# Decoder of two layers on one core: first loads reordered, a weight rounded in batch 0, banded operands zeroed and normalised inside the linear stage

## The chip, the cores and the metric

The kernel runs on one core of one Trainium2 chip. Its engines have instruction streams of their own: TensorE (PE, matmuls and transposes into PSUM), VectorE (DVE), ScalarE (ACT), GpSimd (POOL), and SyncE (SP), which here only issues DMAs. They meet at semaphores. The metric is the device time of one execution in microseconds, lower is better.

## What is computed

x is 8 batches of 256 tokens with 512 channels, all float32. Every block is residual on a layer norm of x:

```
layer 0: x += causal attention(LN x)   16 heads of 32, ALiBi, then W_o
         x += wkv recurrence(k = LN x, v = ctx)   over 256 steps, per channel
         x += qdq8(LN x) @ qdq8(weight).T         fp8 (e4m3) rounding per block of 128
layer 1: x += banded attention(LN x)   32 heads of 16, window of 8, then proj + bias
         x += cross attention(LN x, ctx)   weights wq and wp rounded to int8 per row
         x += routed mixture of experts(LN x)     8 experts, top 2
```

In qdq8 a block of 128 numbers is divided by (its largest magnitude / 448), rounded to float8_e4m3, and multiplied back. The feed-forward weight (512 x 512, `w_ffn`) goes through this once, the normalised x for each batch.

## The kernel before

x (`X`) stays in SBUF throughout. The program is a row of stages: causal attention with the wkv recurrence woven in, the linear (fp8) stage, the banded stage, the cross stage, the routing and the experts. Every engine runs the stages in the same order, and `stage_over(eng, n)` makes each wait until the residuals of stage n are all in `X`. W (24576 words per partition) and scr (15360) are shared out by hand with `area(tile, start, ...)`, so a buffer can be written only once what stood in the same words has been read.

**The start (L2586 to L2702).** SP issues constants, `w_ffn`, the first batch of x, `w_qkv0`, two small columns (decay, first), the rest of x, `w_o0`, `w_q`, `w_p`, bias rows and the first ctx. `dve_prep` (L2001) casts two constants, waits for `w_ffn` and rounds it in place with `through_fp8` (L1110); `pe_prep` (L2041) transposes it in 16 blocks into four PSUM banks; ACT copies these to `Wf` (`act_take_weights`, L2056), then takes the exponential of decay. DVE waits for that exponential (`dve_wkv_start`, L592), takes the statistics of batch 0 (`ln_stats`, L538), POOL does three Newton steps for 1/sqrt (`ln_newton`, L550), DVE normalises (`ln_apply`, L562). PE waits for `w_qkv0` and starts the causal stage with the turn (transpose, L697) of normalised x.

**The causal stage.** A batch has 8 steps; an Attention object writes out, per step, PE's list: transposes of the probabilities of two steps ago (`T0`, `T1`), scores (`S`), values of three steps ago (`V`), and between them the projections q, k, v (L691), the turns of x and the output projection for this or the next batch, each in one of three PSUM banks. A bank is filled by PE and freed by the engine that copies it out: ACT the x, k and T0, DVE the q, v and T1. PE waits for the bank to be free. DVE's list (`order`, L974) holds the maxima of each step's scores (L906), those copies, the statistics and the normalising of the next batch (steps 1 and 3), the recurrence of earlier batches, and in the first two batches the rounding of `w_q` and `w_p` to int8, in the places that `PREP_AT` (L972) gives; it is put behind the maxima of its step and ahead of the copies of that step.
The tail of the stage (584 to 636) is the recurrence of the last two batches: scans, products and reciprocals on DVE (L628 to L654), exponentials on ACT, three products on POOL (L660, L663, L668).

**The linear stage.** First PE transposes the int8 weights and ACT copies them out (L2047, L2067); POOL writes a small tile of zeros and issues from it the DMA that clears the expert rows in DRAM (L2639 to L2643). Then `over_steps` runs steps 0 to 9, two batches deep: normalise batch s, block maxima and scales, ACT multiplies, DVE rounds in four instructions (`fp8_round`), ACT multiplies back, PE turns (L2153) and projects (L2161), DVE adds (L2102) two steps later. In step s DVE also takes the statistics of batch s + 1; POOL's Newton steps follow them. SP issues `w_qkv1`, `w_kv` and 32 pieces of `w_p1` at the stage's start.

**The banded stage's start.** DVE takes statistics of batch 0, POOL does Newton (L1385) and then sets five buffers to zero (L1387): `QBD` (8192 words per partition), `bKT` (1088), `VW` (4096), `PB[0]` and `PB[1]` (512 each). PE and ACT wait for `zero_keys` (L1221, L1273) before their first instruction of the stage.

## Time and profile before

| | |
|---|---|
| median of 3 runs | 2482.28 us (2481.39 to 2487.75) |
| profiled execution | 2487.05 us, span 2485.2 us, granted TensorE clock 0.924 |
| PE busy | 87% |
| DVE, ACT, POOL busy | 70%, 49%, 27% |
| chain that ended last | PE 78%, DVE 9%, POOL 4%, ACT 3%, issue 3% |
| causal stage with its tail | until 636 us |
| linear stage | 636 to 740 us |
| PE without work | 740 to 758.6 us |

The span is one execution; times in it are counted from its start. The chain is followed back from the last instruction, at each step to what released it. The table's stage borders are read from the timeline. A clock of 1.00 in the profile is 2.4 GHz, 0.50 is 1.2 GHz.

### The profile page before, as it was taken

The numbers are of one execution on the slowest core, as the hardware profiler recorded it, in microseconds if no ns is written. First come the engines' busy times: TensorE is split into PE (matmuls) and PEld (weight loads), VectorE is DVE, ScalarE is ACT, GpSimd is POOL, SyncE is SP. The second block draws the span as 40 slices with busy tenths as digits, with TensorE's granted clock in tenths as the row PEclk, the third lists the DMA queues.
The fourth block names the chain that finished last, engine by engine and source line by source line (L and its number), as shares of the span: only waits on it lengthen the run. The fifth ranks groups of instructions, "written<-read, shape, count | busy, mean of one in ns | idle before, by whom it ended". The sixth has DMA issues, their size and how long they took to land.

```text
span 2485.2 us, 35474 instructions
## 1 busy us (share of the span) xinstructions
PE 2173.9 (87%) x11480; PEld 1677.5 (67%) x11480; DVE 1746.6 (70%) x2715; ACT 1217.8 (49%) x2246; POOL 676.3 (27%) x892
## 2 busy tenths in 40 slices
PE   5999999993577999999769999981599999999997
PEld 3666666652235877788547888871488888888885
DVE  3467777778763666665556777532499999999996
ACT  2444444441443333344223344222488888888884
POOL 1021112112333011010121212113235555555452
PEclk9999999996698999999889999855799999999998
DMA  5000000000600000000053343207213332233110
GB/s 217 1 1 9 8 8 8 2 8 16 268 1 13 13 12 12 13 16 15 16 98 82 84 89 75 47 18 330 86 39 136 146 138 82 105 140 136 45 42 9
DMA packets 85465, 160.65 MB, mean 65 GB/s; under 512 B 39482, under 2 KB 64314, under 8 KB 81152
## 3 DMA queue, kind: packets, MB, share of 16 engines
q1 hardware_dynamic: 68448, 113.75, 14.7%
q0 software_dynamic: 11312, 35.55, 4.0%
q10 hardware_dynamic: 5616, 10.23, 1.4%
q8 instruction: 49, 0.80, 0.1%
q14 instruction: 40, 0.33, 0.0%
HBM read 98.51 MB, written 33.18 MB: 53 GB/s over the span
## 4 chain that ended last, share of the span: by engine, by line
PE 78%; DVE 9%; POOL 4%; ACT 3%; issue 3%; DMA 1%; SPq 1%; DVEq 0%; ACTq 0%; POOLq 0%; PEldq 0%
PE ps L691 23%; PE ps L2411 8%; PE ps L2413 8%; PE ps L2412 8%; PE ps L1141 4%; PE ps L1460 4%; PE ps L767 3%; PE ps L741 3%; PE ps L1163 2%; PE ps L697 2%; PE ps L1444 1%; PE ps L727 1%; PE ps L2406 1%; POOL sorted_rows L2295 1%; PE ps L1152 1%
## 5 line engine op out<-in xcount | busy, mean ns | idle before, releaser
L2525 DVE TENSOR_TENSOR ring<-W,ring 128x1024 fp32r<-128x1024 f32 x390 | 468.6, 1248 | 30.6 <-ACT ring_last L2485 19.4
L2485 ACT CAST ring<-W 128x1024 fp32r x390 | 397.7, 1052 | 124.3 <-PE ps L2413 115.4
L691 PE MATMUL ps<-scr,W 128*128 128x256 f32 (+1 forms) x1408 | 333.4, 381 | 9.7 <-DVEq L1800 2.6
L691 PEld LDWEIGHTS ps<-scr,W 128*128 128x128 f32 (+1 forms) x1408 | 248.6, 186 | 45.7 <-issue 4.2
L691 PE MATMUL ps<-W,scr 128*128 128x512 f32 x512 | 246.4, 626 | 8.2 <-DVEq L1808 4.8
L2411 PE MATMUL ps<-ring,rows_turned 128*128 128x512 f32 x546 | 217.0, 397 | 6.4 <-DVE ring L2525 6.4
L2413 PE MATMUL ps<-ring,rows_turned 128*128 128x512 f32 x546 | 214.5, 393 | 0.0
L2412 PE MATMUL ps<-ring,rows_turned 128*128 128x512 f32 x546 | 214.3, 393 | 0.0
L2569 POOL TENSOR_SCALAR scr<-scr,cst 128x512 f32<-128x512 f32 x38 | 135.4, 3563 | 198.9 <-ACT scr L2468 198.7
L554 POOL TENSOR_TENSOR small<-small 128x2 f32<-128x2 f32 x120 | 35.3, 294 | 560.2 <-DVE small L547 554.0
L691 PEld LDWEIGHTS ps<-W,scr 128*128 128x128 f32 x512 | 97.7, 200 | 111.4 <-issue 99.6
L855 ACT ACTIVATE scr<-ps,small 128x128 f32<-128x128 f32 (+1 forms) x256 | 104.1, 419 | 121.1 <-DVE small L906 120.9
L1237 ACT COPY scr<-ps 128x512 f32<-128x512 f32 x64 | 37.4, 585 | 219.8 <-PE ps L1152 219.8
L1141 PEld LDWEIGHTS ps<-scr,W 128*128 128x128 f32 x1024 | 122.6, 192 | 3.3
L2411 PEld LDWEIGHTS ps<-ring,rows_turned 128*128 128x128 f32 x546 | 103.5, 189 | 27.8 <-issue 7.0
L1141 PE MATMUL ps<-scr,W 128*128 128x48 f32 x1024 | 120.4, 271 | 0.0
L1460 PE MATMUL ps<-W 128*128 128x33 f32 x768 | 119.3, 289 | 0.0
L2413 PEld LDWEIGHTS ps<-ring,rows_turned 128*128 128x128 f32 x546 | 103.2, 189 | 21.7
L2412 PEld LDWEIGHTS ps<-ring,rows_turned 128*128 128x128 f32 x546 | 103.4, 189 | 20.7
L1251 ACT ACTIVATE W<-ps,cst 128x256 f32<-128x256 f32 x256 | 96.7, 492 | 38.8 <-PE ps L691 38.8
L1460 PEld LDWEIGHTS ps<-W 128*128 128x128 f32 x768 | 111.1, 212 | 0.4
L2571 POOL TENSOR_TENSOR cst<-cst,scr 128x512 f32<-128x512 f32 x38 | 104.1, 2739 | 11.2 <-DMA cst<-out_x,cst 8.4
(303 smaller groups left out, 4693.1 us busy)
## 6 DMA issues: line engine op xcount, KB each, us to landing
W<-in_w SPq DMA_DIRECT2D x16, 2048.0 KB, 12.1
W<-in_wo SPq DMA_DIRECT2D x8, 2048.0 KB, 17.4
sorted_rows<-scr POOLq DMA_DIRECT2D x1, 10062.0 KB, 43.6
rowb<-sorted_rows ACTq DMA_DIRECT2D x39, 256.0 KB, 2.7
query_rows<-q_high SPq DMA_DIRECT2D x64, 128.0 KB, 3.0
key_rows<-k_high SPq DMA_DIRECT2D x64, 128.0 KB, 3.2
W<-in_w_qkv SPq DMA_DIRECT2D x2, 3072.0 KB, 12.6
W<-in_ctx_t SPq DMA_DIRECT2D x8, 512.0 KB, 3.8
```

The costliest lines, as they stand in the source:

```text
L691: last = pe.matmul(o, w(k), x(k), start=(k == 0), stop=(k == KT_D - 1))
L855: last = act.activation(PR[:, u % 2, h, 0:nk], scores_at(st, u)[:, h // 2, h % 2, :], ACT.Exp, bias=negmax[:, u % 2, h:h + 1], accum_out=r ...
L1141: last = pe.matmul(o[:, b * WIDE:(b + 1) * WIDE], QBD[:, g * NBLK + b, :, :].rearrange("p h q -> p (h q)"), bKT[:, j, BLK * b:BLK * b + WI ...
L1251: last = act.activation(QBD[:, (2 * n + h // 4) * NBLK:(2 * n + h // 4 + 1) * NBLK, h % 4, :], o[:, 0:T].rearrange("p (b q) -> p b q", b=N ...
L1460: last = pe.matmul(ps[:, 6 + j // 2, c:c + DH0 + 1], cPT[:, k, 4 * j + h, t * P:(t + 1) * P], cV[par][k][:, 4 * j + h, :], start=(k == 0), ...
L2411: pe.matmul(o, x[0], w[0], start=start, stop=False)
L2412: pe.matmul(o, x[1], w[0], start=False, stop=False)
L2413: return pe.matmul(o, x[0], w[1], start=False, stop=stop)
L2485: act.copy(ring[slot][:, 0, :], chunk_of_weights(off[c >= UPS], c)).then_inc(ex["chunk_high"], 1)
L2525: dve.tensor_tensor(ring[slot][:, 1, :], chunk_of_weights(off[c >= UPS], c), ring[slot][:, 0, :].bitcast(F32), ALU.subtract).then_inc(ex[" ...
L2569: ch.done(pool.tensor_scalar(YS, YS, gate_of[:, i:i + 1], None, ALU.mult))
L2571: ch.done(pool.tensor_tensor(XR, XR, YS, ALU.add))
```

## The change

- SP's order at the start is constants, first batch of x, `w_qkv0`, decay and first, `w_o0`, `w_ffn`, rest of x, then as before. In the linear stage SP issues `w_qkv1`, waits until PE has transposed the rounded feed-forward weight, then issues `w_kv` and the pieces of `w_p1`.
- The fp8 rounding of `w_ffn` is cut in four parts, placed in batch 0 of the causal stage at steps 1 to 4 (`PREP_AT`). Its transposes and copies to `Wf` stand at the start of the linear stage, ahead of those of the int8 weights. `dve_wkv_start` follows the normalising of batch 0.
- POOL sets `QBD` to zero behind its causal work; `bKT`, `PB` and 20 of 32 parts of `VW` ahead of the Newton steps of the linear stage's first batch; the other 12 parts after these steps and after ACT's last weight copy.
- Statistics of banded batch 0 are taken in linear step 7, Newton follows on POOL at the end of its linear work, the normalising is in step 8.
- `raw_f`, `raw_q`, `raw_p`, `KH0`, `zeros`, the linear stage's x tiles and `fp8_tmp` have other places in W and scr.

```diff
-        KH0 = area(W, 18432, KT_D, 4 * T).rearrange("p j (h k) -> p j h k", k=T)
+        KH0 = area(W, 20480, KT_D, 4 * T).rearrange("p j (h k) -> p j h k", k=T)
...
-                    return dve_prep_int8(dve, ch, n // 3, n % 3)
+                    return dve_prep_int8(dve, ch, n // 3, n % 3) if n < 6 else dve_prep_fp8(dve, ch, n - 6)
...
-            PREP_AT = {(0, 5): [0], (0, 6): [1], (0, 7): [2], (1, 1): [3], (1, 2): [4], (1, 3): [5]}
+            PREP_AT = {(0, 1): [6], (0, 2): [7], (0, 3): [8], (0, 4): [9], (0, 5): [0], (0, 6): [1], (0, 7): [2], (1, 1): [3], (1, 2): [4], (1, 3): [5]}
...
             ch.fresh()
+            ln_stats(dve, ch, st, 0)
+            normalise_x(0)
             if st.causal:
                 dve_wkv_start(dve, ch)
-            ln_stats(dve, ch, st, 0)
-            normalise_x(0)
...
@@ dve_banded
-            ch.fresh()
-            ln_stats(dve, ch, st, 0)
-            normalise_x(0)
             st.over(dve, step)
...
@@ pool_banded
-            ch.fresh()
-            ln_newton(pool, ch, st, 0)
-            for t in (QBD, bKT, VW, PB[0], PB[1]):
-                ch.done(pool.memset(t, 0.0))
-            pool.sem_inc(zero_keys, 1)
             st.over(pool, step)
...
-        raw_f, raw_q, raw_p = (area(W, 10240 + 2048 * i, KT_D, D) for i in range(3))
+        raw_f, raw_q, raw_p = (area(W, at, KT_D, D) for at in (17420, 12288, 14336))
...
@@ dve_prep
-            dve.wait_ge(prep_loaded[0], 16)
-            through_fp8(dve, ch, raw_f.rearrange("p a (b c) -> p (a b) c", c=P), prep_tmp, blockmax, blockinv,
-                        16).then_inc(prep_ready[0], 1)
+
+        def dve_prep_fp8(dve, ch, part):
+            src, bits = raw_f.rearrange("p a (b c) -> p (a b) c", c=P), prep_tmp
+            if part == 0:
+                dve.wait_ge(prep_loaded[0], 16)
+                ch.done(fp8_steps(dve, ch, src, blockmax, blockinv))
+                ch.done(dve.tensor_tensor(src, src, over_block(blockinv, 16), ALU.mult))
+            elif part == 1:
+                ch.done(dve.tensor_scalar(bits.bitcast(U32), src.bitcast(U32), 0x7F800000, None, ALU.bitwise_and))
+                ch.done(dve.tensor_scalar(bits, bits, 2.0 ** -6, 1.5 * 2.0 ** 20, ALU.max, ALU.mult))
+            elif part == 2:
+                ch.done(dve.tensor_tensor(src, src, bits, ALU.add))
+                ch.done(dve.tensor_tensor(src, src, bits, ALU.subtract))
+            else:
+                dve.tensor_tensor(src, src, over_block(blockmax, 16), ALU.mult).then_inc(prep_ready[0], 1)
...
@@ pe_prep
+        def pe_prep_weights(pe):
             pe_turn_weights(pe, 0, raw_f, ident, 0)
-            pe.wait_ge(prep_free, KT_D)
-
-        def pe_prep_int8(pe):
             pe_turn_weights(pe, 1, int_q, ident_b, KT_D)
...
-        def act_prep_int8(act):
+        def act_prep_weights(act):
+            act_take_weights(act, Wf, 0)
             act_take_weights(act, WqI, KT_D)
...
@@ dve_linear
                 if following:
                     ln_stats(dve, ch, lin_norm, s + 1)
+                elif own:
+                    ln_stats(dve, ch, banded, 0)
+                else:
+                    if before:
+                        for t in range(TT):
+                            ln_apply(dve, banded, 0, t).then_inc(banded.xn_ready, 1)
...
         def pool_linear(pool, ch):
+            for t in (bKT, PB[0], PB[1], VW[:, 12:, :, :]):
+                ch.done(pool.memset(t, 0.0))
             ch.fresh()
             ln_newton(pool, ch, lin_norm, 0)
+            pool.wait_ge(prep_free, 3 * KT_D + 1)
+            ch.done(pool.memset(VW[:, 0:12, :, :], 0.0))
+            pool.sem_inc(zero_keys, 1)
...
             over_batches(pool, batch)
+            ch.fresh()
+            ln_newton(pool, ch, banded, 0)
...
@@ sync
             sp.dma_start(cst[:, :], consts_in).then_inc(s_consts, 16)
-            sp.dma_start(raw_f, w_ffn).then_inc(prep_loaded[0], 16)
             sp.dma_start(X[:, 0:TT, :], x_in[:, 0:TT, :]).then_inc(s_x0, 16)
             sp.dma_start(Wqkv0, w_qkv0).then_inc(s_w, 16)
             for dst, src in ((NEG_EXP, decay), (FIRST, first)):
                 sp.dma_start(col[:, dst:dst + 4], src).then_inc(s_small, 16)
+            sp.dma_start(Wo0, w_o0).then_inc(s_wo, 16)
+            sp.dma_start(raw_f, w_ffn).then_inc(prep_loaded[0], 16)
             sp.dma_start(X[:, TT:NT, :], x_in[:, TT:NT, :]).then_inc(s_x, 16)
-            sp.dma_start(Wo0, w_o0).then_inc(s_wo, 16)
...
-            for dst, src in ((Wqkv1, w_qkv1), (Wkv, w_kv)):
-                sp.dma_start(dst, src).then_inc(s_w2, 16)
+            sp.dma_start(Wqkv1, w_qkv1).then_inc(s_w2, 16)
+            sp.wait_ge(prep_full, KT_D)
+            sp.dma_start(Wkv, w_kv).then_inc(s_w2, 16)
...
@@ gpsimd
             pool_attention(pool, ch, causal)
+            ch.fresh()
+            pool.wait_ge(causal.x_done, NT)
+            ch.done(pool.memset(QBD, 0.0))
             stage_over(pool, 1)
...
@@ scalar
-            act_take_weights(act, Wf, 0)
             act.wait_ge(s_small, 16 * 2)
```

## Rows read from the trace of the kernel before

**Rows 1.** Chain of waits, first 100 us: start, duration, what it was.
```profile
1.18 6.10 DMA W<-in_w_ffn
...
19.63 2.30 DVE W L1115
...
32.69 1.95 PE ps L697 x8
```

**Rows 2.** Timeline, seams: start, duration, engine, line, operation, out<-in, [idle before <-releaser].
```profile
639.53 0.18 POOL L554 TENSOR_TENSOR small<-small 128x2 f32<-128x2 f32 x1 [0.27 <-DVE small L547]
...
643.99 0.59 ACT L2071 COPY rowb<-ps 128x512 f32<-128x512 f32 x1 [0.76 <-PE ps L2053]
...
752.28 6.06 POOL L1387 MEMSET scr<- 128x1088 f32 x4
```

**Rows 3.** Chain of waits, end of the linear stage and start of the banded stage.
```profile
739.26 0.70 DVE X L2102
...
745.36 6.87 POOL W L1387
...
753.50 3.68 POOL scr L1387
...
758.64 1.95 PE ps L697 x8
...
761.26 3.80 PE ps L691 x8
```

**Rows 4.** DMA issues of the first 100 us: size, median us to landing.
```profile
W<-in_w_qkv SPq DMA_DIRECT2D x1, 3072.0 KB, 13.9
...
X<-in_x SPq DMA_DIRECT2D x1, 512.0 KB, 6.9
```

**Rows 5.** Timeline, the start.
```profile
2.12 0.57 SPq L2591 DMA_DIRECT2D W<-in_w_qkv  x1
...
12.45 1.23 DVE L1105 TENSOR_SCALAR scr<-W 128x2048 uint32<-128x2048 uint32 x1
...
14.97 2.29 DVE L1107 TENSOR_TENSOR W<-W,scr 128x2048 f32<-128x2048 f32 x1
...
26.68 1.28 DVE L541 BATCH_NORM_STATS2 small<-X 128x6 f32<-128x512 f32 x2
...
31.99 1.00 DVE L565 TENSOR_SCALAR scr<-X,small 128x512 f32<-128x512 f32 x2 [3.35 <-POOL small L557]
```

**Rows 6.** Timeline of DVE, batch 0 of the causal stage.
```profile
56.68 0.17 DVE L547 TENSOR_SCALAR small<-small 128x2 int32<-128x2 int32 x1
...
67.03 0.69 DVE L965 COPY scr<-ps 128x512 f32<-128x512 f32 x1 [1.83 <-PE ps L691]
```

**Rows 7.** Chain of waits, batch 0 of the causal stage.
```profile
63.55 3.43 PE ps L691 x8
...
68.27 0.44 PE ps L697 x4
```

**Rows 8.** Timeline, DVE beside POOL: causal tail and banded start.
```profile
617.39 3.06 POOL L668 TENSOR_TENSOR W<-W 128x1024 f32<-128x1024 f32 x1 [4.52 <-DVE W L638]
618.46 3.07 DVE L644 TENSOR_TENSOR W<-W 128x1024 f32<-128x1024 f32 x1
621.71 6.59 DVE L646 RECIPROCAL W<-W 128x256 f32<-128x256 f32 x4 [0.17 <-PEq L821]
...
745.40 7.11 DVE L565 TENSOR_SCALAR scr<-X,small 128x512 f32<-128x512 f32 x1 [3.34 <-POOL small L557]
```

**Rows 9.** Timeline of PE, linear stage.
```profile
723.84 7.13 PE L2161 MATMUL ps<-W,scr 128*128 128x512 f32 x16 [2.69 <-ACT scr L2137]
```

**Rows 10.** Windows: stretch, its length, each engine's busy time (instructions), PE clock, DMA share, GB/s.
```profile
38.00:41.00 3.00, 3.00 (x11) 2.47 (x10) 0.42 (x1) 0.00 (x0) 0.00 (x0) 0.66 0.00 0
...
720.00:725.00 5.00, 2.31 (x12) 1.48 (x11) 3.50 (x8) 3.39 (x10) 0.00 (x0) 1.00 0.01 3
...
764.00:768.00 4.00, 3.85 (x11) 2.80 (x9) 0.11 (x1) 2.92 (x8) 0.00 (x0) 0.61 0.00 0
```

More of the change, by code:

```diff
@@ L1108, in fp8_round @@
             return dve.tensor_tensor(src, src, tmp, ALU.subtract)
-        def through_fp8(dve, ch, src, tmp, top, inverse, n):
-            ch.done(fp8_steps(dve, ch, src, top, inverse))
-            ch.done(dve.tensor_tensor(src, src, over_block(inverse, n), ALU.mult))
-            ch.done(fp8_round(dve, ch, src, tmp))
-            return dve.tensor_tensor(src, src, over_block(top, n), ALU.mult)
         def pe_banded(pe):
@@ L2078, in decoder @@
         lin_norm = Norm(lin)
-        lin_x = [area(scr, at, TT, D) for at in (0, 3072)]
+        lin_x = [area(scr, at, TT, D) for at in (11072, 12096)]
         lin_steps = [(blockmax[:, 8 * i:8 * i + 8], blockinv[:, 8 * i:8 * i + 8]) for i in range(2)]
-        fp8_tmp = area(scr, 2048, 2 * KT_D, P)
+        fp8_tmp = area(scr, 13120, 2 * KT_D, P)
         def dve_linear(dve, ch):
@@ L2332, in decoder @@
         out_rows = out.rearrange("p n d -> (p n) d")
-        zeros = area(scr, 6656, ROW)
+        zeros = area(scr, 3136, ROW)
         zero_rows = sem("zero_rows")
@@ L2661, in _ @@
             stage_over(act, 1)
-            act_prep_int8(act)
+            act_prep_weights(act)
             act_linear(act)
@@ L2700, in _ @@
             stage_over(pe, 1)
-            pe_prep_int8(pe)
+            pe_prep_weights(pe)
             pe_linear(pe)
```

## The prediction

> **What bounds the kernel now.** I read the page's busy shares and chain first: TensorE (PE) is the bound of the long stages, so an edit inside them counts only where PE is made to wait. Then the chain of waits over the first 100 us, and the timelines at the two seams behind the causal stage. Three stretches exist in which PE has nothing to do, and the change touches all three.
>
> The start: PE's first turn of normalised x begins at 32.69 [rows 1]. The chain there is one transfer (w_ffn lands at 7.28), VectorE's (DVE's) rounding of it until 21.93, PE transposes of it and ScalarE's (ACT's) copies of these, and only then the layer norm of batch 0.
> The seam causal to linear (636): the chain runs through DVE and GpSimd (POOL), whose Newton steps start at 639.53 [rows 2]; PE is no bound there.
> The seam linear to banded: the last residual ends at 739.96, PE's next instruction starts at 758.64; it waits for POOL, which writes zeros for 13 us behind the layer norm [rows 2, 3].
>
> **1. The start.** The rounding leaves the front, and x and w_qkv no longer queue behind w_ffn (1024 KB). w_qkv was issued at 2.12 [rows 5] and landed 13.9 later, at 16.02 [rows 4]. Its 3072 KB came behind x, which was issued just before it (about 1.64) and landed 6.9 later, at 8.54: 3072 KB in 7.48 us, 411 KB/us. Without w_ffn's 1024 KB ahead (2.5 us) it lands at 13.5. x lands as much earlier, at about 5.9. From the start of its statistics (26.68 [rows 5]) to PE it was 6.0 us, and three small casts (estimated at 0.5 us together) stand before them, so normalised x is there at about 12.4. PE waits for w_qkv before anything else: that transfer is now last, and PE starts at 13.6. Gain 32.69 - 13.6 = 19.1 us. DVE's wait for ACT's exponential of decay, now behind the normalising, ends with that small transfer, right behind w_qkv, well before DVE's first copy of q: nothing. The rest of x lands near 27 (3584 KB behind w_qkv, w_o and w_ffn) and is asked for near 36. Bounds of the start: PE at 13 if the transfers run a little faster, at 15 if DVE's part is what is late.
>
> **2. The rounding inside batch 0.** DVE gets 5.14 us behind the statistics of step 1 (7.31 to 12.45 at the start), 2.52 in step 2, 4.66 in step 3, 2.30 in step 4 [rows 1, 5]: 14.6 us. I lay them over the old times of batch 0.
> - The statistics end at 56.85 [rows 6]; with 5.14 behind them DVE takes the maxima of step 2 from 62.0 to 62.65 (4 us late, which PE does not feel: its transposes of them come two steps later), the second part to 65.15, and copies the first v to 65.85. PE's second v needs that bank and began at 63.55 [rows 7]: it now begins at 65.95 and ends 3.43 later, at 69.4.
> - Maxima of step 3 to 66.5, normalising (1.0 [rows 5]) to 67.5, third part to 72.15, copy of the second v (0.69; it began at 67.03 [rows 6]) to 72.85. PE's turn of the next x needs that bank: it began at 68.27 [rows 7], now 72.9, 4.6 late.
> - The fourth part (2.30) lies behind the maxima of step 4, which PE delivers 4.6 late as all else; it ends at about 79.6, when PE's next q is there. Nothing more is lost.
> In the chain PE works without a gap between these points, so nothing is made up: +4.6 us. Bounds: 0 (later gaps take it up) and 14.6 (nothing is hidden).
>
> **3. The seam to the linear stage.** POOL gets, ahead of its Newton steps, the zeroing of bKT, both PB and 20 of the 32 parts of VW. The four memsets took 6.06 together [rows 2], VW alone 3.68 [rows 3]; minus 12/32 of 3.68 (1.38) this is 4.7 us. Newton started at 639.53, with nothing else between it and POOL's DMA issue, so all of it is in series: +4.7. DVE's small instructions there and the memsets hold each other up (below), and the 1.4 us memset of the rest of VW falls where DVE computes the first block scales: +0.5. The weight side gains 16 fp32 transposes (3.7 us at the start of the program) and four ACT copies: ACT's last copy ended at 644.58 [rows 2], now at about 648.5 to 649, while the scales, ready at about 645.6 before, come at 650.8: hidden by 2 us; without the memsets it would be what is late. SP holds back w_kv and the 32 small transfers behind it for about 4 us; they are asked for some 80 us later. Sum +5.2, bounds 3.5 (the weight side alone) and 7.5 (each DVE instruction waits out a memset).
>
> **4. The zeroing of QBD** (6.87 [rows 3]) goes behind POOL's last product of the causal tail, which ends at 620.45. DVE then has one tensor_tensor that was held until that product ended, four reciprocals until 628.3, and more tensor_tensors from there [rows 8]. The same rows show the danger: a DVE tensor_scalar, 0.5 us at the start [rows 5], took 7.11 beside this very memset, and the tensor_tensor 3.07. I take it that the waiting tensor_tensor gets in first or is not held, and that the memset lies under the reciprocals: 0. Bounds 0 and +6.9 (the memset gets in before the waiting instruction, and holds it).
> The Trainium skill (SBUF — State Buffer, Who interferes with whom) has a rule for it: a VectorE instruction with two SBUF inputs contends only with a GpSimd instruction that reads SBUF, not with one that only writes. By this rule the price is 0 whichever comes first, since a memset only writes. The 3.07 us agrees (that POOL instruction reads), and no row has a memset beside a tensor_tensor with two SBUF inputs.
>
> **5. The seam to the banded stage.** Statistics of banded batch 0 move into linear step 7, the normalising into step 8. In step 7 they put off by 2 us a residual that PE must see before it projects; PE waited for ACT there, until 723.84 [rows 9], and DVE's residual now ends at about the same time: 0.3 late. Newton is then done by 729, the normalising by 730; the last residual is at 739.96 + 0.3. PE finds zeros, weights and xn ready: first turn at about 740.4 instead of 758.64: -18.2 us.
> The clock: the granted clock was 1.00 before 740, the 2.4 GHz level, over gaps of PE of 2.7 us [rows 9, 10]; after the idle stretch it stood at 0.50, 1.2 GHz, and over 764 to 768 it was 0.61, so it rose at about 767. With one us of idle time I expect it to stay. The first eight matmuls of q took 3.80 [rows 3]: at twice the clock -1.9; the eight turns 1.95 against twice 0.44 for four [rows 3, 7]: -1.1, of which 0.3 lies under ACT's copies. Together -2.7, bounds 0 and -4.
>
> **Sum:** -19.1 + 4.6 + 5.2 + 0 - 18.2 - 2.7 = -30.2 us. Against the profiled execution's own 2487.05 (2485.2 span and 1.85 around it) this gives 2456.9; that execution was 4.8 above the median, and from the median 2482.28 it is 2452.1: 2452.
>
> **The rivals.**
> - A, the engines hold each other: the QBD memset holds DVE's tensor_tensor. +6.9, 2459. For it: the 7.11 us. Against: that is an instruction of another kind. 0.13.
> - B, batch 0 hides nothing: the parts cost 14.6 instead of 4.6, 2462. For it: PE has no gaps there. Against: DVE sat idle before its instructions, 1.83 us before the copy at 67.03 [rows 6]. 0.08.
> - C, batch 0 hides more, or PE's later waits for ACT take it up: cost 0 to 2.4, 2448 or 2450. 0.14.
> - D, the change does not do what it says at the banded seam: PE finds another wait at 740 and starts where it did: -18.2 and -2.7 fall away, 2473. It would have to be the transfers of w_kv and w_p1. 0.04.
> - E, slower than before: TensorE's clock. It rose at about 40.0 (0.66 over 38 to 41 [rows 10]), 7.4 us after PE's restart at 32.69. In the new batch 0 PE stalls twice for over 2 us. If the clock fell there and stayed low, each us of it costs half a us of a stage in which PE is the bound; 61 us at 1.2 GHz eat the 30 us, 100 us give 2502. Against it: gaps of 2.7 us left it at 1.00. 0.03.
>
> **Numbers.** The forecast has 0.58. Its own bounds: the start 18 to 19.7 (a later rise of the clock costs up to 1), part 2 2.4 to 8, part 3 3.5 to 7.5, part 5 18 to 22: together about 2446 to 2459. The range for 8 in 10 takes in C and A and most of B: 2444 to 2461. About 0.3% (7.4 us) is what a measurement of this kernel can tell from no change; D comes near that border and E is beyond it: faster 0.94, same 0.03, slower 0.03.
>
> **What would show it.** The first turn (L697) at 13 to 14; in batch 0 PE's second v late by 2.4 and its turn of the second x by 4.6, against a shift of 19; Newton of the linear stage 5 us later after the stage's start; the reciprocals of the causal tail following without delay; PE idle for under 1.5 us at the last seam, with the clock at 1.00 through it. Wrong it would be if PE's wait at 13.6 were for DVE rather than w_qkv, if PE stood still in batch 0 for much over 5 us, or if a DVE instruction of 7 us stood at 620.

## The result and the profile after

The changed kernel takes 2452.25 us (median of 4 runs, 2448.79 to 2458.47), beside 2482.87 for the kernel before on the same chip (median of 4, 2481.39 to 2487.75). The ratio is 0.9876, with a 95% interval of 0.9852 to 0.9900: faster by 30.6 us, where 30.2 had been forecast for a time of 2452. The profiled execution took 2452.41 with a span of 2450.6 and a granted clock of 0.932; it is 34.6 us shorter than the profiled execution of before.

The page changed little: 71% of DVE instead of 70, 28% of POOL instead of 27, and the same 78% of PE in the chain.

```profile
PE 2161.9 (88%) x11465; PEld 1671.5 (68%) x11480; DVE 1740.7 (71%) x2715; ACT 1218.2 (50%) x2246; POOL 682.6 (28%) x893
```

So the difference is read from marks in the two timelines. Each is the same instruction in both kernels. ([rows 7] has the turn of the second x at 68.27: the chain counts a piece only from the end of the one before it. In the timeline that turn starts at 68.11.)

| mark | before | after | shift | added since the mark above |
|---|---|---|---|---|
| first turn of normalised x | 32.69 | 14.02 | -18.7 | -18.7 |
| turn of the second x | 68.11 | 54.25 | -13.9 | +4.8 |
| last residual of the causal tail ends | 635.71 | 621.30 | -14.4 | -0.5 |
| ACT's first scaling of the linear stage | 645.59 | 635.65 | -9.9 | +4.5 |
| last residual of the linear stage ends | 739.96 | 731.92 | -8.0 | +1.9 |
| first turn of the banded stage | 758.64 | 731.98 | -26.7 | -18.6 |
| first banded scores | 782.20 | 753.03 | -29.2 | -2.5 |
| last banded scores | 1205.92 | 1176.79 | -29.1 | +0.1 |
| end | 2485.2 | 2450.6 | -34.6 | -5.5 |

The last line is no part of the change, as the experiments show; up to the last banded scores the change gave 29.1 us.

**The start and batch 0.** The chain of the first 55 us, which answers to [rows 1, 4, 7] (start, duration, what it was):

```profile
1.64 12.18 DMA W<-in_w_qkv
14.02 1.95 PE ps L697 x8
...
38.59 2.20 DVE small L1097
41.30 2.30 DVE W L1996
...
46.75 0.69 DVE scr L965
...
53.51 0.70 DVE scr L965
54.25 0.66 PE ps L697 x4
```

The start is one transfer, w_qkv, as forecast. DVE had normalised x by 12.90 (the first row below), so about one us lies between the two. Behind 36 us the chain, which stood on PE in [rows 7], runs in part on DVE: L1097 and L1996 belong to the first part of the rounding. The second part stands ahead of the first of the two v copies (L965), the third ahead of the second, and PE waits for these copies, as the releasers in this timeline of DVE and PE say too:

```profile
11.90 1.00 DVE L565 TENSOR_SCALAR scr<-X,small 128x512 f32<-128x512 f32 x2 [3.37 <-POOL small L557]
...
16.63 8.18 PE L691 MATMUL ps<-scr,W 128*128 128x256 f32 x24 [0.68 <-ACT scr L874]
25.33 5.57 PE L691 MATMUL ps<-scr,W 128*128 128x256 f32 x24 [0.52 <-DVE scr L959]
...
47.49 3.70 PE L691 MATMUL ps<-W,scr 128*128 128x512 f32 x8 [2.20 <-DVE scr L965]
...
54.25 0.66 PE L697 MATMUL ps<-cst,scr 128*128 128x128 f32 x4 [1.78 <-DVE scr L965]
```

Not all of the +4.8 lies at these copies. The first 24 matmuls of the projections took 8.18, and 7.79 (from 35.30) in the kernel before: 0.4 us is lost here, ahead of any rounding. From their end to the turn of the second x it was 29.44 us, and 25.02 before: the rounding costs 4.4.

The 0.4 is the clock. The next 24 matmuls of the same size took 5.57, and the eight turns at 14.02 took the 1.95 that they took at the banded seam of before under a clock of 0.50; so PE started at the lower level. The profile's windows print 1.00 here, but they do so for any time without a record of the clock, and the first record of this trace starts at 22.2, with 1.00. In the kernel before, whose windows do show 0.50 here, the clock rose 7.4 us behind the first turn; here the record starts 8.2 behind it.

**The causal tail.** Timeline beside [rows 8] (start, duration, engine, line, operation, out<-in, [idle before <-releaser]):

```profile
602.98 3.06 POOL L668 TENSOR_TENSOR W<-W 128x1024 f32<-128x1024 f32 x1 [4.51 <-DVE W L638]
604.06 3.08 DVE L644 TENSOR_TENSOR W<-W 128x1024 f32<-128x1024 f32 x1
605.99 6.92 POOL L2650 MEMSET W<- 128x8192 f32 x1
607.31 6.59 DVE L646 RECIPROCAL W<-W 128x256 f32<-128x256 f32 x4 [0.17 <-PEq L821]
```

The zeroing of QBD (L2650) took 6.92, as long as where no DVE instruction ran beside it (6.92 with the zeroing put back, below), and DVE's instructions have their times: 3.08 and 6.59 as in [rows 8]. The tensor_tensor (L644) ended at 607.14, 1.10 behind POOL's product and inside the memset. Neither held the other.

**The seam to the linear stage,** beside [rows 2]:

```profile
624.92 1.05 DVE L547 TENSOR_SCALAR small<-small 128x2 int32<-128x2 int32 x1
624.92 4.55 POOL L2117 MEMSET scr<- 128x1088 f32 x4
624.99 1.72 DVE L2023 TENSOR_SCALAR scr<-cst,small 128x128 f32<-128x128 f32 x4
...
629.64 0.19 POOL L554 TENSOR_TENSOR small<-small 128x2 f32<-128x2 f32 x1 [0.17 <-POOL scr L2117]
...
633.07 0.59 ACT L2068 COPY rowb<-ps 128x512 f32<-128x512 f32 x1 [0.76 <-PE ps L2049]
...
635.65 2.45 ACT L2142 ACTIVATE scr<-scr,small 128x128 f32<-128x128 f32 x8 [1.99 <-DVE small L1099]
```

Newton (L554) now waits for POOL's own four memsets of 4.55 us. ACT is through with the weights at 633.66 and stands idle for 1.99 until the scales come: the weight side is hidden by the 2 us that were forecast.

**The linear stage and the banded seam.** Timeline of PE, beside [rows 9] and [rows 3], then two windows, one within the projection of 714.15 and one behind the banded stage's first turn (stretch, length, busy of PE, PEld, DVE, ACT, POOL, granted clock, DMA share, GB/s):

```profile
671.13 8.60 PE L2171 MATMUL ps<-W,scr 128*128 128x512 f32 x16 [2.73 <-DVE X L2105]
...
682.00 7.11 PE L2171 MATMUL ps<-W,scr 128*128 128x512 f32 x16 [1.39 <-DVE X L2105]
...
714.15 8.80 PE L2171 MATMUL ps<-W,scr 128*128 128x512 f32 x16 [2.87 <-DVE X L2105]
...
724.06 7.13 PE L2171 MATMUL ps<-W,scr 128*128 128x512 f32 x16 [0.24 <-ACT scr L2147]
...
731.98 1.09 PE L697 MATMUL ps<-cst,scr 128*128 128x128 f32 x8 [0.78 <-DVE X L2105]
```

```profile
716.00:717.00 1.00, 1.00 (x3) 0.48 (x2) 0.96 (x2) 0.00 (x0) 0.92 (x2) 0.50 0.00 0
...
734.00:738.00 4.00, 3.59 (x16) 2.83 (x16) 0.37 (x1) 2.10 (x6) 0.57 (x1) 1.00 0.00 0
```

The projection of batch 6 took 8.80 instead of 7.13: for more than 3 us of it the granted clock was at 0.50, the 1.2 GHz level. Such a slow projection is nothing new: both kernels have two in this stage, besides its first projection (9.86 before, 9.31 after). In the kernel before they were at other batches; here the first with the projection behind it (the other, at 702.60, took 8.62):

```profile
681.04 8.80 PE L2161 MATMUL ps<-W,scr 128*128 128x512 f32 x16 [2.73 <-DVE X L2102]
...
691.90 7.11 PE L2161 MATMUL ps<-W,scr 128*128 128x512 f32 x16 [1.17 <-DVE X L2102]
```

What follows a slow one tells its price. Inside the stage PE waits for DVE before each projection, and behind a slow one only for 1.17 or 1.39 instead of 2.73: from one projection to the next it is 10.9 us with a slow one (671.13 to 682.00, 681.04 to 691.90) and 10.7 without (682.00 to 692.72). Behind batch 6 there is next to no wait, so there a slow one costs its whole 1.7: 9.91 from 714.15 to 724.06. At the banded seam PE's turn follows the last residual (it ends at 731.92) after 0.06 us, and the clock is 1.00 over 734 to 738, 2 to 6 us behind that turn; before it was still 0.61 over 764 to 768, 5 to 9 us behind it [rows 10].

### The profile page after: what moved, and what is told of

It is laid out like the page before. It is cut to its first block, busy times and chain, and to the rows that moved or that the text cites. A ratio compares the mean times of both kernels' runs of the same rounds, so it can differ in the third digit from the quotient of the medians.

```text
span 2450.6 us, 35465 instructions
## 1 busy us (share of the span) xinstructions
PE 2161.9 (88%) x11465; PEld 1671.5 (68%) x11480; DVE 1740.7 (71%) x2715; ACT 1218.2 (50%) x2246; POOL 682.6 (28%) x893
## 4 chain that ended last, share of the span: by engine, by line
PE 78%; DVE 9%; POOL 4%; ACT 3%; issue 3%; DMA 1%; SPq 1%; DVEq 0%; ACTq 0%; POOLq 0%; PEldq 0%; another core or an unknown queue 0%
PE ps L691 23%; PE ps L2421 8%; PE ps L2423 8%; PE ps L2422 8%; PE ps L1133 4%; PE ps L1444 4%; PE ps L767 3%; PE ps L741 3%; PE ps L1155 2%; PE ps L697 2%; PE ps L727 1%; PE ps L2416 1%; PE ps L1428 1%; POOL sorted_rows L2305 1%; PE ps L1144 1%
## 5 line engine op out<-in xcount | busy, mean ns | idle before, releaser
L2535 DVE TENSOR_TENSOR ring<-W,ring 128x1024 fp32r<-128x1024 f32 x390 | 468.9, 1250 | 30.4 <-ACT ring_last L2495 18.5
L691 PE MATMUL ps<-scr,W 128*128 128x256 f32 (+1 forms) x1408 | 330.9, 379 | 10.8 <-DVEq L1784 2.6
L691 PE MATMUL ps<-W,scr 128*128 128x512 f32 x512 | 241.3, 615 | 10.0 <-DVEq L1792 4.4
L554 POOL TENSOR_TENSOR small<-small 128x2 f32<-128x2 f32 x120 | 36.0, 300 | 519.3 <-DVE small L547 512.9
```

The source lines that it names most:

```text
L691: last = pe.matmul(o, w(k), x(k), start=(k == 0), stop=(k == KT_D - 1))
L2535: dve.tensor_tensor(ring[slot][:, 1, :], chunk_of_weights(off[c >= UPS], c), ring[slot][:, 0, :].bitcast(F32), ALU.subtract).then_inc(ex[" ...
```

## The experiments

Each edit stands against the changed kernel. Those measured together ran on one chip, beside the kernel before; "marks" are those of the table.

**The same kernel again, twice.** Both are the changed kernel, without an edit.

> The changed kernel once more, as the control of this set. Theory (each seam gives and costs what the two traces show: the start -18.7, batch 0 +4.3, the POOL memsets +4.5, the seam to banded about -19 and the clock behind it -2.5): the same marks as before within 0.1 us where no clock change lies between: first turn of x (L697) at 14.0, turn of the second x at 54.25, first ACT scaling of the linear stage 14.35 us after the last causal residual ended, 452 to 453 us between marks of the causal stage only if the clock does not dip. Ratio to the kernel before 0.987 to 0.989. On the dip of the granted clock to 0.50 near 716 (linear stage, 8.80 us for a projection of 7.13): theory 1, it belongs to the new order of work there (statistics ahead of the residual that PE waits for) and comes again at the same batch; theory 2, it is chance: it is elsewhere or absent, and the linear stage from first scaling to last residual is 94.4 to 96.3 us.

> The changed kernel on the same chip as e9 and e11. Marks as in e1 to 0.4 us; ratio to the kernel before 0.986 to 0.989.

Medians of 2458.62 (6 runs; before 2486.04; ratio 0.9886, 0.9862 to 0.9911) and 2451.85 (5 runs; before 2482.93; ratio 0.9885, 0.9867 to 0.9903). Up to the last banded scores both profiled executions are within 0.5 us of the first, and in both the projection of batch 6 is the slow one again (8.80). Behind this the two part by 9 us, in the cross stage. Windows from the last banded scores to the routing, first of the first repeat, then of the second:

```profile
1179.00:1663.00 484.00, 411.01 (x2534) 342.16 (x2548) 282.08 (x574) 159.39 (x253) 91.31 (x262) 0.86 0.34 82
```

```profile
1179.00:1671.00 492.00, 419.80 (x2535) 348.71 (x2549) 281.17 (x562) 158.68 (x251) 90.86 (x262) 0.85 0.33 80
```

The same work by the same program takes 484 and 492 us: PE's busy time grows by 8.8 with the clock 0.01 lower, and the other engines' does not. Over all profiled executions this stage took 482 to 495 us, and more where more of it was at the low clock (127 us of 483 in the changed kernel's first, 157 of 495 in the longest). So up to 9 us at the end of a single execution say nothing of an edit made ahead of that stage; the marks do.

**The rounding left out.** It leaves out the fp8 rounding of the feed-forward weight.

```diff
         def dve_prep_fp8(dve, ch, part):
+            if part < 4:
+                if part == 0:
+                    dve.wait_ge(prep_loaded[0], 16)
+                    dve.sem_inc(prep_ready[0], 1)
+                return
```

> Leaves out the fp8 rounding of the feed-forward weight altogether (the unrounded weight is used), so DVE has no extra work in batch 0. Theory 1 (the four parts cost 4.3 us of PE time in batch 0, the rest of their 14.6 us is hidden): PE's turn of the second x at 50.0 instead of 54.25, everything behind it 4.2 to 4.3 us earlier, time 4.3 us below the changed kernel. Rival (the 4.3 us is not from the parts but from the start itself, as a late w_ffn or the transfers): the turn stays at 54. Second rival (the saving is given back later, because PE has waits for ACT in batches 0 and 1): turn at 50 but the last causal residual no earlier than 619.5 instead of 621.3.

Median 2451.62 (4 runs, 2441.06 to 2453.03; before 2486.04; ratio 0.9849, 0.9815 to 0.9883). The turn of the second x came at 49.60, 4.65 earlier than in the changed kernel. From the end of the first 24 matmuls it was 25.04 us, as in the kernel before (25.02) and 4.4 less than in the changed kernel: that is the whole price of the rounding, and the 10 us that remain of its 14.6 are hidden. (The rest is the clock at the start: here these matmuls took 7.80.) The causal tail ended 4.1 earlier, the first banded scores came 5.4 earlier. The 1.4 between these is the linear stage, in which the slow projection fell on batch 5, and the step from batch 6 to 7 took 8.22 instead of 9.91:

```profile
699.59 8.80 PE L2175 MATMUL ps<-W,scr 128*128 128x512 f32 x16 [2.95 <-DVE X L2109]
...
710.43 7.10 PE L2175 MATMUL ps<-W,scr 128*128 128x512 f32 x16 [1.17 <-DVE X L2109]
...
718.65 7.13 PE L2175 MATMUL ps<-W,scr 128*128 128x512 f32 x16 [0.24 <-ACT scr L2151]
```

**The parts put elsewhere.** The rounding is cut in six. Scales, first product and the two bit steps stand behind DVE's first three copies of q, the addition behind the maxima of step 0, the subtraction in step 1, the last product in step 4.

```diff
-            PREP_AT = {(0, 1): [6], (0, 2): [7], (0, 3): [8], (0, 4): [9], ...
+            PREP_AT = {(0, 0): [11], (0, 1): [8], (0, 4): [9], ...
...
+                    if st.causal and isinstance(b, int) and b == 0 and n < 3:
+                        last.then_inc(st.free[st.bank(kind, n)], 1)
+                        return dve_prep_fp8(dve, ch, (0, 4, 1)[n])
```

> The same rounding, in seven smaller pieces where DVE is idle: scales behind the first copy of q of the ramp, the multiplication behind the second, the two tensor_scalars behind the third, the addition behind the maxima of step 0, the subtraction behind the statistics of step 1, the last product in step 4. Theory 1 (the 4.75 us are the two PE stalls behind late copies of v): DVE is idle 5, 3.6 and 3.8 us before these copies of q, so all pieces fit: PE's turn of the second x at 49.5 to 50.0, as without rounding at all, 4.3 to 4.8 below the changed kernel. Rival (the copies of q are late instead, as w_ffn lands only near 19 and each piece pushes the next): PE loses 1 to 3 us in the ramp and the gain is half. Rival (the total of DVE's work in batch 0 counts, not its place): no gain.

Median 2449.27 (4 runs, 2446.33 to 2453.92; before 2483.75; ratio 0.9850, 0.9825 to 0.9876). The turn of the second x came at 49.05, 5.2 earlier: 4.3 of it behind the first 24 matmuls (25.11 us, 25.02 before), 1.0 within them, by the clock (7.13). The rounding is there, and costs 0.1. All but that of its 4.4 us was the place of the parts, in front of the v copies, not DVE's 14.6 us of work. The first banded scores were 5.3 earlier.

**The memsets in the causal tail.** bKT, both PB and the 20 parts of VW are zeroed right behind QBD.

```diff
+            for t in (bKT, PB[0], PB[1], VW[:, 12:, :, :]):
+                ch.done(pool.memset(t, 0.0))
             stage_over(pool, 1)
@@ pool_linear
-            for t in (bKT, PB[0], PB[1], VW[:, 12:, :, :]):
-                ch.done(pool.memset(t, 0.0))
```

> The memsets of bKT, both PB and 20 parts of VW (4.55 us) stand behind the one of QBD in the causal tail, not ahead of the first Newton steps of the linear stage. Theory 1 (the memsets are the last to end by 2.0 us, ACT's weight copies come next: its last copy ended 12.35 us after the last causal residual, the scaling began at 14.35): scaling begins 12.4 to 12.5 us after that residual, gain 1.9 us, and its releaser is now ACT itself or PE. Rival (the memsets cost their full length): gain 4.5, scaling at 9.9. Rival (memsets beside DVE's last products hold them): DVE's L651, L653 take over 1.3 us each and the tail ends later by up to 4.5, no gain. By the rule that a GpSimd instruction that only writes does not hold a tensor_tensor with two SBUF inputs (SBUF page of the Trainium skill) these stay at 1.23 us.

Median 2448.30 (4 runs, 2447.16 to 2459.53; before 2486.04; ratio 0.9860, 0.9826 to 0.9895). The first scaling came 12.25 after the last causal residual instead of 14.35: 2.1 gained, not 4.5. Newton starts 4.4 earlier and the scales are ready at 631.28 (DVE's reciprocal of 0.20 from 631.08), but now ACT, busy with the weights, is late, and begins to scale at 633.61. The first banded scores are 3.5 earlier: 2.1 from here, 1.4 because the slow projections fell on batches 3 and 5 and not on 6. The timeline of its tail and seam:

```profile
613.02 4.46 POOL L2650 MEMSET scr<- 128x1088 f32 x4
614.12 1.23 DVE L651 TENSOR_TENSOR W<-W 128x1024 f32<-128x1024 f32 x1 [0.18 <-PEq L821]
...
625.23 0.19 POOL L554 TENSOR_TENSOR small<-small 128x2 f32<-128x2 f32 x1 [0.26 <-DVE small L547]
...
633.61 2.44 ACT L2140 ACTIVATE scr<-scr,small 128x128 f32<-128x128 f32 x8
```

DVE's tensor_tensor of two SBUF inputs (and its twin at 615.38) was issued and run inside the memsets, at the usual 1.23. This is the row that the kernel before did not have. The Trainium skill's rule (SBUF — State Buffer, Who interferes with whom), that such an instruction contends only with a GpSimd instruction that reads SBUF, agrees with it.

**An instruction that reads, in the place of the memset.** Half of QBD is zeroed by subtracting it from itself.

```diff
-            ch.done(pool.memset(QBD, 0.0))
+            half = W[:, 0:4096]
+            ch.done(pool.tensor_tensor(half, half, half, ALU.subtract))
+            ch.done(pool.memset(W[:, 4096:8192], 0.0))
```

> Half of QBD (4096 words) is zeroed by a POOL tensor_tensor that subtracts it from itself, so an instruction that reads SBUF, the other half by a memset. 1024 words of such a product took 2.17, so 4096 take about 8.7 us, from 606. Theory 1 (only a reading POOL instruction holds a DVE tensor_tensor with two SBUF inputs; the Trainium skill, SBUF page): DVE's L644, which ran from 606.04 to 607.14 beside the memset, is either first and POOL waits 1.1 (then L651 at 614 waits until about 616 and the tail ends 2 us later), or is held for 8.7 us and the tail ends 8 to 9 us later; reciprocals stay 1.65 each. Rival (any POOL instruction holds it equally, and in the changed kernel the order merely fell well): L644 ends at 607.14 as with the memset and nothing moves but POOL.

One run, 2454.07 (before 2483.75). Its timeline:

```profile
602.47 3.08 DVE L644 TENSOR_TENSOR W<-W 128x1024 f32<-128x1024 f32 x1
604.42 7.99 POOL L2651 TENSOR_TENSOR W<-W 128x4096 f32<-128x4096 f32 x1
605.72 6.59 DVE L646 RECIPROCAL W<-W 128x256 f32<-128x256 f32 x4 [0.17 <-PEq L821]
```

The long delay of DVE, one of the two outcomes that had been expected, did not come. DVE's waiting tensor_tensor ended at 605.55, 1.10 behind POOL's product (which ran from 601.39 to 604.45), as with the memset: POOL's next instruction, though it reads, did not get ahead of it. POOL's 7.99, counted from 605.55 to its end at 612.41, would be 6.86, so POOL may have waited; what its instruction would take alone was not measured. The reciprocals have 6.59 beside a reading instruction too. This run therefore does not tell by its time whether the kind of POOL's instruction mattered; for the price of the change it did not.

**The weights into the tail as well.** PE turns the three weights and ACT copies them during the last causal batch, with the memsets behind QBD.

```diff
-        PREP_BANKS = (2, 3, 6, 7)
+        PREP_BANKS = (2, 3, 0, 7)
...
+        def tail_weights(b, i):
+            at = {1: 0, 3: 1, 4: 2}
+            return [("weights", at[i], -2, None)] if isinstance(b, int) and b == NB + 1 and i in at else []
```

> As e3, and PE's transposes and ACT's copies of all three weights also stand in the causal tail, where both are idle, in three pieces (steps 1, 3 and 4 of the last batch); only the step matrix stays at the start of the linear stage. Theory 1 (behind the memsets the next thing late is ACT's row of weight copies): the first scaling of the linear stage comes 9.8 to 10.0 us after the last causal residual, as in the kernel before, against 14.35 in the changed kernel and 12.3 in e3; time 4.5 us below the changed kernel. Rival (PE and ACT pass their banks on late in the tail and hold DVE, whose chain sets the end of it): the last causal residual 2 to 6 us later, which eats the gain. Rival (scaling is bound by something that neither moves, such as GpSimd's DMA issue): no change from 12.3.

Median 2450.53 (4 runs, 2446.16 to 2458.89; before 2483.75; ratio 0.9867, 0.9833 to 0.9901). The first scaling came 11.08 after the tail, 3.3 less than in the changed kernel, where 4.4 had been expected. And the tail ended 1.5 later, mostly since the last of the reciprocals waited for PE's weights (first row), and DVE's normalising, 1.00 elsewhere, took 2.14 beside a memset that ACT's earlier end had released (last two rows):

```profile
613.69 1.75 DVE L646 RECIPROCAL W<-W 128x256 f32<-128x256 f32 x1 [1.18 <-PEq L827]
...
630.06 2.14 DVE L565 TENSOR_SCALAR scr<-X,small 128x512 f32<-128x512 f32 x2 [2.65 <-POOL small L557]
630.30 1.62 POOL L2127 MEMSET scr<- 128x1536 f32 x1 [0.28 <-ACT rowb L2076]
```

A VectorE tensor_scalar is held by the memset, beside which a tensor_tensor ran free. The Trainium skill (the same section) has this difference as well: a tensor_scalar can use the port pair that GpSimd writes through, a tensor_tensor shares only the reading side. Net: the first banded scores 3.5 earlier, as with the memsets alone, and as there the slow projections were not on batch 6.

**The normalising of banded batch 0 put back** to the banded stage's start; the zeroing stays early.

```diff
@@ dve_banded
+            ln_stats(dve, ch, st, 0)
+            normalise_x(0)
             st.over(dve, step)
...
@@ pool, behind the linear stage
+            ln_newton(pool, ch, banded, 0)
...
```

> Undoes one part of the change: statistics, Newton steps and normalising of banded batch 0 stand at the start of the banded stage again; the zeroing stays where the change put it. Theory 1: PE's first turn of the banded stage comes 6.0 us after the last residual (old trace: statistics 740.09, normalised 0.55 us after 745.36, all without the memsets beside it) instead of 0.06; the linear stage is 0 to 0.2 shorter in its last projections. If the clock stays at 1.00 over a gap of 6 us, the loss is 6 us; if it falls to 0.50 as it did over the old gap of 19 us, 8 to 9 us. So of the old 18.7 us of idle time 13 were the zeroing and 6 the layer norm. Rival (PE was to find another wait there): first turn at once, no loss. Also tells of the dip near 716: without the moved statistics, theory 1 of e1 has no dip there.

Median 2467.35 (5 runs, 2459.53 to 2473.09; before 2486.04; ratio 0.9927, 0.9900 to 0.9954): 8.7 above the changed kernel beside it. Its chain, and the windows:

```profile
737.65 0.56 DVE scr L565
...
738.34 1.96 PE ps L697 x8
...
740.96 3.79 PE ps L691 x8
```

```profile
738.00:742.00 4.00, 2.98 (x11) 2.43 (x12) 0.66 (x2) 1.17 (x2) 2.73 (x2) 0.50 0.00 0
```

The residual had ended at 732.18; the first turn is 6.16 behind it, the clock fell to 0.50 within this wait (0.76 over 734 to 738), and the first eight q matmuls took 3.79 as before the change. Counted from that residual the first banded scores came 8.6 later: 6.1 of wait and 2.5 of clock. The linear stage had a slow batch 6 here too (8.83, from 714.38), though the moved statistics were not in it: it is not they that slow it. From first scaling to last residual it was 96.10 long, and 96.20 with them in the first repeat: the moved statistics and normalising cost the linear stage 0.1 us.

**The zeroing put back** behind the linear stage; the normalising stays early.

```diff
@@ gpsimd, behind the linear stage
+            for t in (QBD, bKT, VW, PB[0], PB[1]):
+                ch.done(pool.memset(t, 0.0))
+            pool.sem_inc(zero_keys, 1)
             pool_banded(pool, ch)
...
```

> Undoes the other part at the last seam: all five memsets (12.9 us) stand at the start of the banded stage again, the layer norm of banded batch 0 stays inside the linear stage. Theory 1 (the old 18.7 us were 12.9 of zeroing behind 5.8 of layer norm, each saved by its own part): PE's first turn 13.0 to 13.3 us after the last residual, with the clock then at 0.50, and the first scores 15 to 16 us later after that residual than in the changed kernel; the linear stage's first scaling 12.3 us after the last causal residual, as in e3. Rival (both parts had to go before PE could start earlier, each alone gives nothing): 18.7.

One run, 2471.95 (before 2482.93). The scaling of the linear stage came 2.1 sooner after the tail, as with the memsets in the tail, and the first turn of the banded stage 13.47 after the last residual (which ended at 727.00), behind the memsets, the first of which began at 727.45:

```profile
740.47 1.96 PE ps L697 x8
...
743.09 3.80 PE ps L691 x8
```

Against the changed kernel: -4.9 by the end of the linear stage, +13.4 of wait and +2.5 of clock, +11.0 at the first banded scores. (Of the 4.9, 1.2 was there at the tail's end, 2.1 is the seam, and 1.6 comes from a first projection that starts 12.03 behind the scaling instead of 13.60. POOL, without its last memset, was through with most of the Newton steps of batch 1 when DVE's tensor_tensors of the rounding began; where they met, such steps took 1.2 instead of 0.2.) With the last experiment: layer norm and zeroing had stood one behind the other, and their waits add, 6.1 and 13.4 against the 18.6 that both gave. The clock does not add: either wait alone costs its whole 2.5, so it is given back only by doing both.

**The old order of loads:** w_ffn ahead of x and w_qkv, all else as changed.

```diff
             sp.dma_start(cst[:, :], consts_in).then_inc(s_consts, 16)
+            sp.dma_start(raw_f, w_ffn).then_inc(prep_loaded[0], 16)
...
-            sp.dma_start(raw_f, w_ffn).then_inc(prep_loaded[0], 16)
```

> Undoes one part: w_ffn is loaded second again, ahead of x and w_qkv; the rounding stays in batch 0. Theory 1 (PE's start waits for w_qkv, whose place in the row of transfers decides): w_qkv lands 2.5 us later, PE's first turn at 16.4 to 16.6 instead of 14.0, nothing else changes, so of the 18.7 us at the start 2.4 are the load order and 16.3 the rounding that left the front. Rival (DVE's layer norm is what is late): the first turn moves by the shift of x alone, also 2.5, but DVE's normalising then ends at 14.4 and is PE's releaser. Second rival (only bandwidth ramp: w_qkv lands where it did): no change. Read by marks of the trace.

One run, 2463.22 (before 2483.75). Its chain, from the first turn on:

```profile
15.94 1.95 PE ps L697 x8
...
18.55 7.37 PE ps L691 x24
```

In batch 0 the clock fell here, from its timeline of PE:

```profile
48.58 5.40 PE L691 MATMUL ps<-W,scr 128*128 128x512 f32 x8 [2.21 <-DVE scr L965]
```

w_qkv, issued at 2.12, lands at 15.74, 1.9 later (2.4 to 2.6 had been expected), and PE's first turn is 1.9 later: of the 18.7 us of the start 16.8 are the rounding's leaving, 1.9 the order. But the first 24 matmuls took 7.37 instead of 8.19, since the clock rose sooner behind the first turn, so by their end only 1.1 of it was left, and as much at the turn of the second x. At the causal tail's end it was +0.3, no more than two executions of the changed kernel differ there. Its end was 10.8 late for another reason, the cross stage of 495 us; this one run can't say whether the order is worth 1 us of the total.

**The version that comes out of these.** The parts elsewhere and the memsets in the tail; and a second one with the weights too, those of q a step earlier, the expert rows' zeros issued from the tail, and the last memset of VW held until the scales of batch 0 are done.

```diff
@@ second version alone
+            at = {1: 0, 2: 1, 4: 2}
+            pool.wait_ge(lin["steps_ready"], 1)
```

> e7 and e3 together, without the weights in the tail. Theory 1: first scores of the banded stage 7.5 to 9 us before the changed kernel's (5.3 from the spread, 2.1 from the memsets, up to 1.5 from a dip of the clock less); time 5 to 9 us lower. Rival (clock in the cross stage takes it back): time within 3 us of e10.

> The changed kernel with the rounding spread as in e7, the memsets and the clearing DMA of the expert rows in the causal tail, the weights' transposes and copies in the tail (steps 1, 2 and 4), and the last memset of VW put off until the first block scales of the linear stage are done (in e8 it held DVE's normalising, 2.14 us for 1.00). Theory 1 (what the marks gave adds up): turn of the second x 5.2 us before the changed kernel, last causal residual 5 to 5.5 before it, first scaling of the linear stage 9 to 9.9 us behind that residual against 14.35, so the first scores of the banded stage 9.5 to 11.5 us earlier than in e10, and the time 7 to 11 us lower. Rival (the cross stage takes it back by its clock: over e1 to e8 it took 482 to 496 us, the more the longer the clock stood at 0.50): the marks as said but the time no more than 3 us lower.

The first: 2443.51 (5 runs, 2438.39 to 2453.03; ratio 0.9847, 0.9824 to 0.9870). The second: 2445.45 (5 runs, 2441.08 to 2452.13; ratio 0.9849, 0.9833 to 0.9864). The changed kernel beside them took 2451.85, the kernel before 2482.93. Batch 0 of the first, timeline of PE:

```profile
13.99 1.94 PE L697 MATMUL ps<-cst,scr 128*128 128x128 f32 x8 [13.99 <-DMA W<-in_w_qkv]
...
48.92 0.60 PE L697 MATMUL ps<-cst,scr 128*128 128x128 f32 x4
```

34.93 from first turn to second instead of 40.23: 4.3 by the parts' places, 1.0 by the clock (the first 24 matmuls took 7.22). Its last banded scores are 8.7 earlier than the changed kernel's (of which 1.0 is that clock, and 1.2 the linear stage, whose slow projections fell on batches 2 and 4), and its median is 8.3 below that of the changed kernel beside it; the intervals of the two ratios just touch. The second version's scores were 10.1 earlier, but its tail ended 2.4 later than the first version's and its median is no better; the two are not told apart. Both medians are below the changed kernel's and the kernel before's.

## Why the prediction was right

By its steps:

- **The start: -19.1 forecast, -18.7 measured.** Right in kind and in what is last: w_qkv at 13.82 (forecast 13.5), normalised x at 12.9 (12.4).
- **The rounding in batch 0: +4.6, measured +4.8 between the marks, 4.4 of it the rounding's.** Counted from the end of the first 24 matmuls, the turn of the second x came 29.44 or 29.45 us later in all nine kernels with the parts in steps 1 to 4, and 25.02 to 25.11 later in the five without them there. Point by point too: the second v copy began at 53.51 (forecast 72.15, less 18.67 of shift: 53.5). The other 0.4 is the later rise of the clock, which the forecast named only as a bound of the start; that the sum of both lies so near 4.6 is in part luck. Laying the parts into the old times of one batch was enough, because PE works there without a gap and the copies have fixed places in DVE's order. The stages behind gave back 0.5 up to the tail's end.
- **The seam to the linear stage: +5.2, measured +4.5.** The memsets took 4.55 (forecast 4.7). The 0.5 for mutual holding was too much: L547 and L2023 were held (1.05 for 0.17, 1.72 for the 0.87 of the kernel with the memsets in the tail), but under the memsets for which Newton waits anyway, and the second memset (1.51) lay beside a reduction that it did not slow.
- **The zeroing of QBD: 0, measured 0.** The forecast left open whether the waiting tensor_tensor would get in first or not be held. It was not held: it ended inside the memset, which itself was no longer than alone, and with the memsets in the tail two such instructions were issued and run inside one.
- **The end of the linear stage: +0.3, measured +1.9.** The mis-sized term. The moved statistics cost 0.1 to 0.2 (96.20 against 96.10 us of stage without them, both with a slow batch 6). What came instead is the slow projection on batch 6, the one place where DVE's wait does not take it up: 1.7 us. In five kernels with the moved statistics in which it fell elsewhere the stage was 94.5 to 95.1 long, beside 94.36 before; with a slow batch 6 it was 96.1 to 96.4, but for the kernel with the zeroing put back (94.6), whose first projection came 1.6 sooner. The forecast had looked at clock falls over the seam, not at where they lie in the stage.
- **The banded seam: -18.5 forecast (the sum's -18.2 has the 0.3 of the line above in it), -18.6 measured; the clock -2.7, measured -2.5.** It is shown to hang on the wait: 2.5 us were lost again when either half was undone.

The sum of these is -29.2 in the profiled execution (-30.2 forecast); the median's -30.6 adds what the cross stage and the rest happened to give. The two repeats had -27.4 and -31.1, so that the median came within 0.4 us of the forecast is luck; that the steps came within 1 us in sum is not, though it needed errors of both signs.

The rivals. A (memset holds the tensor_tensor, +6.9) is out by the rows of the tail. B and C (14.6 or 0 to 2.4 in batch 0) are out by the kernel without the rounding; later waits took up 0.5 at most. D is out: PE's turn had the last residual for its releaser, 0.06 behind it. E as a cost is out, but its mechanism exists. In the changed kernel PE's two waits of 2.20 and 1.78 in batch 0 left the clock up, and the causal stage behind them is 0.5 shorter than before. In three of the other kernels (the old load order, the zeroing that reads, the zeroing put back) it fell to 0.50 for some 3 us behind the first of these waits, and the second v took 5.40 instead of 3.70. It rose again by itself, and cost nothing: PE would have waited for DVE's copy anyway, and the turn of the second x came at the same 29.44.

## What to carry to other kernels

Work moved under a busy stage is priced by its place in the engine's order, not by its length: 14.6 us of DVE cost 4.4 in front of two copies for which PE waits, and 0.1 in other places of the same batch. Where two things stand one behind the other in a wait (here normalising and zeroing), each can be moved for its own length, but what the clock loses only comes back with the last of them. A chain's row can start later than its instruction; compare timeline with timeline. When a long stage varies by itself by 10 us, judge edits ahead of it by marks ahead of it.

## What was not expected of the hardware

- The granted clock falls to 0.50 for some 3 us now and then in a stage in which PE has work, in the kernel before as in all others, in the linear stage each time in a wait of 2.6 to 3.1 us or in the projection behind it, but not at every such wait (that of 692.72 in the changed kernel, 2.74, had a projection of 7.11). Which batches it meets moves with the timing of what went before. What decides it was not found; what it costs depends on the wait behind it.
- The cross stage had 124 to 157 us at the low clock in executions of nearly the same program, and 482 to 495 us of length, some 0.4 us for each us of low clock. This is most of the scatter of the medians.
- A later start of PE by 1.9 us was half paid back by a faster row of projections (7.37 for 8.19); the best version had 7.22 with a start at 13.99. What sets this is when the clock rises. The time of the first 24 matmuls is 5.57 plus half of the stretch from their start to the first record of a clock of 1.00, less 0.2, in each of six kernels compared: 8.18 (record at 22.2), 8.43 (22.7), 7.80 (21.6), 7.35 (22.4, from 18.55), 7.22 (20.2), and 7.79 in the kernel before, from 35.30 to a rise that the windows show at 40.1. The rise came 6.1 to 8.8 us behind the first turn in kernels whose starts are the same within 2 us; why then stays open. It makes up to 1.4 us between two of them (8.51 against 7.13).
- DVE's reciprocals took 6.59 for four beside a memset, beside a reading POOL instruction, and at the old place [rows 8].
